# Graph layer and routed experts on one core: the second norm moved from the graph stage to the units of the first pass

## The edit

The graph stage no longer writes normed tokens. It transposes the tokens as they are before the norm and takes the logits with router weights from which their mean over the features is subtracted; the logits are then scaled by the token's reciprocal deviation and the bias is added in an operation of its own. A row has two further numbers, that scale and the shift, and the scatter of the graph stage sends 134 numbers (the token and all behind it) to a tensor `rows_1` of its own. In the expert stage each unit of the first pass is normed behind its load, one block of 128 rows on ScalarE and one on VectorE, and its scatter carries the normed token on into `rows`; units of the second pass load whole rows as before. The 7 cleared regions of the first pass are waited for ahead of the graph stage's scatters; the 8 of the second pass are cleared later and waited for ahead of the units' scatters. The second half of the outer products is scaled by ScalarE and added by one VectorE operation. The routing runs one turn earlier (LAG 6 to 5), and behind the last turn it covers two chunks, with the steps of the last norm between its operations. GpSimd subtracts the high from the raw weights in pieces of 128 columns.

```diff
-ROW = 2 * P + 4
-W_AT, NEXT_AT, TOKEN_AT = 2 * P, 2 * P + 2, 2 * P + 3
+ROW = 2 * P + 6
+W_AT, NEXT_AT, TOKEN_AT, NORM_AT = 2 * P, 2 * P + 2, 2 * P + 3, 2 * P + 4
-    LAG = 6
+    LAG = 5
+    rows_1 = nc.dram_tensor("rows_1", (NROWS, ROW - P), F32).ap()
# SyncE
             def clear(first, until):
                 for c in range(first, until):
+                    held = rows_1 if c < E - 1 else rows
+                    wide, done = held.shape[1], s_blank[0 if c < E - 1 else 1]
...
-            clear(0, 7)
+            clear(0, E - 1)
             load_x(chunk_of(6))
-            clear(7, 2 * (E - 1) + 1)
...
             for k in range(4, E):
                 store_hi(k)
+            clear(E - 1, 2 * (E - 1) + 1)
# rows_in
+                    if t.index < NU:
+                        sp.dma_start(got[:, g, :, P:ROW], rows_1[bass.ds(at, TILE)].rearrange("(p j) k -> p j k", j=BLK)).then_inc(s_got[g], 16)
+                    else:
+                        sp.dma_start(got[:, g].rearrange("p j k -> p (j k)"),
+                                     rows[bass.ds(at, TILE)].rearrange("(p j) k -> p (j k)", j=BLK)).then_inc(s_got[g], 16)
# GpSimd
-                        pool.indirect_dma_start(out=rows, ..., in_=row[:, r, b, :], ...
+                        pool.indirect_dma_start(out=rows_1, ..., in_=row[:, r, b, P:ROW], ...
-                    last = pool.tensor_tensor(w_raw[k][:, e].bitcast(F32R), w_raw[k][:, e], w_hi[k][:, e].bitcast(F32), ALU.subtract)
+                    for at in range(0, H, P):
+                        raw, hi = w_raw[k][:, e, at:at + P], w_hi[k][:, e, at:at + P]
+                        last = pool.tensor_tensor(raw.bitcast(F32R), raw, hi.bitcast(F32), ALU.subtract)
-            pool.wait_ge(s_blank, 16 * (2 * (E - 1) + 1))
+            pool.wait_ge(s_blank[0], 16 * (E - 1))
# ScalarE, a turn of the graph stage
+            def outer_terms(t):
+                    for b in range(G // 2):
+                        last = act.activation(t_out[:, b, :], ps_out[:, 1, b, :], ACT.Copy, scale=sig[:, t.slot(2), 1, 4 + b:5 + b])
-                norm2(t.back(4), t)
+                outer_terms(t.back(2))
-                copy_t(t.back(4), s_h2t_ps, s_h2t, h2T, s_logit)
-                row_weights(t.back(5))
+                copy_t(t.back(3), s_x1t_ps, s_x1t, x1T, s_logit)
+                row_weights(t.back(4))
# ScalarE, units
+            def normalised(t):
+                if t.index < NU:
+                    act.activation(got[:, g, 0, 0:P], got[:, g, 0, P:2 * P], ACT.Identity, scale=got[:, g, 0, NORM_AT:NORM_AT + 1],
+                                   bias=got[:, g, 0, NORM_AT + 1:NORM_AT + 2]).then_inc(s_unorm[0], 1)
                 gelu(unit(k))
+                if k + IN + 1 in units:
+                    normalised(unit(k + IN + 1))
# VectorE, a turn of the graph stage
+            def scaled_logits(t):
+                dve.tensor_tensor(logit[:], ps_logit, rstd[:, 1].unsqueeze(2).to_broadcast([P, G, E]), ALU.mult).then_inc(s_lsum, 1)
+            def biased_logits(t):
+                return own(dve.tensor_tensor(logit[:], logit[:], bg_s[:].unsqueeze(1).to_broadcast([P, G, E]), ALU.add))
-                times_out(4)
+                add_out()      # t_sum[:, 4:8] = t_out + t_in[:, 4:8], one operation
-                times_out(5)
-                times_out(6)
-                times_out(7)
+                    dve.tensor_copy(row[:, two.index % RING, :, NORM_AT:NORM_AT + 2].rearrange("p g r -> p r g"),
+                                    norm[:, :, 1, :]).then_inc(s_kept, 1)
# VectorE, behind the last turn
-            last_norms(chunk(CHUNKS - 1))
...
-            for k in range(CHUNKS - 3, CHUNKS):
-                last_two(chunk(k))
...
+            signed = last_two(chunk(CHUNKS - 2), last_norms)
+            last_counts(chunk(CHUNKS - 2), signed, last_norms)
...
+            signed = last_two(chunk(CHUNKS - 1), no_norms)
# VectorE, units
+            def normalised(t):
+                if t.index < NU:
+                    dve.tensor_scalar(got[:, g, 1, 0:P], got[:, g, 1, P:2 * P], got[:, g, 1, NORM_AT:NORM_AT + 1],
+                                      got[:, g, 1, NORM_AT + 1:NORM_AT + 2], ALU.mult, ALU.add).then_inc(s_unorm[1], 1)
+                if k + IN + 1 in units:
+                    normalised(unit(k + IN + 1))
# TensorE
-                transposed(two, lambda b: row[:, two.index % RING, b, 0:P], s_h2, s_h2t_ps, (s_h2t, 2, two), -1)
+                turned_rows(two)     # transposes row[:, ..., P:2 * P]
-                        last = pe.matmul(ps_logit[:, b, :], h2T[:, b, :], wg_s[:], start=True, stop=True)
+                        last = pe.matmul(ps_logit[:, b, :], x1T[:, b, :], wg_c[:], start=True, stop=True)
# unit_turned
+                if t.index < NU:
+                    for j in range(BLK):
+                        wait_turn(pe, s_unorm[j], 1, t, 1)
+                else:
+                    wait_slot(pe, s_got, 16, t, 16)
```

More of the change, by code:

```diff
@@ L192, in program @@
         ln_bits = sb("ln_bits", [P, 2, 2, G], I32)
-        rstd = sb("rstd", [P, 2, G])
-        shift = sb("shift", [P, 2, G])
+        norm = sb("norm", [P, 2, 2, G])
+        rstd, shift = norm[:, 0], norm[:, 1]
         logit = sb("logit", [P, G, E])
@@ L304, in program @@
         s_adjin = sem("adj_loaded")
-        s_blank = sem("first_rows_of_regions_cleared")
+        s_blank = [sem(f"first_rows_of_regions_of_pass{k}_cleared") for k in range(PASSES)]
         s_adjt = sem("adj_transposed")
@@ L357, in program @@
         s_got = [sem(f"unit_rows_loaded{i}") for i in range(GR)]
+        s_unorm = [sem(f"block{j}_of_unit_normalised") for j in range(BLK)]
         s_xt = sem("unit_transposed")
@@ L732, in _ @@
                 turn(chunk(k))
[L734 to L738, removed]
+            copy_t(chunk(CHUNKS - 1), s_x1t_ps, s_x1t, x1T, s_logit)
             row_weights(chunk(CHUNKS - 2))
@@ L766, in _ @@
             for k in units[:IN]:
+                normalised(unit(k))
+            for k in units[:IN]:
                 tile_hi(unit(k))
+            normalised(unit(IN))
             for k in units:
@@ L833, in turn @@
             def turn(t, before_):
-                one, mid, two, rt_, pl = t, t.back(2), t.back(3), t.back(5), t.back(LAG)
+                one, mid, two, rt_, pl = t, t.back(2), t.back(3), t.back(4), t.back(LAG)
                 norms = one.real or two.real
@@ L905, in turn @@
                 at = 0
-                for b in range(4):
+                for b in range(G // 2):
                     times_out(b)
@@ L922, in turn @@
                     masked = masks()
+                if t.index == 2:
+                    centre_router()
                 if rt_.real:
[L924 to L927, removed]
+                    biased = biased_logits(rt_)
                 if norms:
@@ L931, in turn @@
                 if rt_.real:
+                    own.sync(biased)
+                    for b in range(G):
+                        last = dve.max(top[:, b, :], logit[:, b, :])
+                    maxed = own(last)
+                if rt_.real:
                     own.sync(maxed)
                     dve.tensor_tensor(diff, top[:, :, 0], top[:, :, 1], ALU.subtract)
-                for b in range(2):
-                    find(b)
                 if norms:
@@ L941, in turn @@
                     positive_out(masked)
-                for b in range(2, 5):
+                for b in range(5):
                     find(b)
@@ new lines, in last_two @@
+                    if b in (2, 5):
+                        norms(2 + b // 3)
+                found = own(last)
+                norms(4)
+                own.sync(found)
+                i0, i1 = top_at[:, :, 0], top_at[:, :, 1]
+                dve.tensor_tensor(pair[:, 0, :], i0, i1, ALU.min)
+                dve.tensor_tensor(pair[:, 1, :], i0, i1, ALU.max)
+                paired = own(dve.tensor_tensor(rt[:, 0, :], i0, i1, ALU.is_lt))
+                norms(5)
+                own.sync(paired)
@@ L1108, in _, with __init__, __call__ @@
-            place_ranks(chunk(CHUNKS - 4))
-            place_rows(chunk(CHUNKS - 4))
-            for k in range(CHUNKS - 3, CHUNKS):
-                last_two(chunk(k))
-                if k > CHUNKS - 3:
-                    place_ranks(chunk(k - 1))
-                    place_rows(chunk(k - 1))
-                last_counts(chunk(k))
+                norms(8)
+            class LastNorms:
+                def __init__(self, t, summed):
+                    self.t, self.at = t, summed
+                def __call__(self, step):
+                    var, a, c, w, y = (ln_tmp[:, i, 1] for i in range(5))
+                    now = ln_bits[:, 1, 1].bitcast(F32)
+                    own.sync(self.at)
+                    if step == 0:
+                        ins = dve.tensor_scalar(var, stats[:, 1, :, 2], 1.0 / D, EPS, ALU.mult, ALU.add)
+                    elif step == 1:
```

(55 more changed lines are left out.)

162 lines of the change are left out of this document (78 added, 84 removed).

## The program it belongs to

```python
def reference(x, adj, ...):                       # x: 128 graphs x 128 nodes x 128 features
    h = layernorm(x)
    o = where(adj <= 0, adj, 1.0)
    gate = lambda w, b: sigmoid(h @ w + b)        # one number for each node
    msg_in  = (einsum('mn,bnd->bmd', o * adj, h) + edge_bias) * gate(gate_weight, bias_gate)
    msg_out = (einsum('mn,bnd->bmd', o.T * adj, h) + out_edge_bias) * gate(out_gate_weight, out_bias_gate)
    x = x + relu(msg_in + msg_out + h * gate(loop_gate, 0))
    xf = layernorm(x)                             # the second norm; 16384 tokens
    top_w, top_i = top_k(xf @ Wg + bg, 2)         # 8 experts, 2 for each token
    top_w = softmax(top_w)
    for e in range(8):
        h = gelu(xf @ W1[e] + b1[e])              # 128 -> 512
        out += w_dense[:, e:e+1] * (h @ W2[e] + b2[e])
    return x + out
```

## Where the time went without the edit

| what | value |
|---|---|
| median of 3 runs | 846.41 us (818.12, 846.41, 886.1) |
| the profiled execution's own time | 818.12 us |
| its span | 814.6 us, 17626 instructions |
| mean granted TensorE clock | 0.892 of full speed |
| PE busy | 694.3 us (85%) |
| DVE busy | 621.6 us (76%) |
| ACT busy | 527.9 us (65%) |
| POOL busy | 489.6 us (60%) |

### Its profile

One profiled execution on the slowest core, in us unless ns is written; L12 is line 12 of the kernel. 1 busy time (PEld: TensorE's weight loads), 2 busy tenths in 40 slices (PEclk: granted clock), 3 DMA queues, 4 the chain that ended last, 5 costly groups with the idle time before them and its releaser, 6 DMA issues.

```text
span 814.6 us, 17626 instructions
## 1 busy us (share of the span) xinstructions
PE 694.3 (85%) x4878; PEld 626.6 (77%) x4878; DVE 621.6 (76%) x2056; ACT 527.9 (65%) x1470; POOL 489.6 (60%) x469
## 2 busy tenths in 40 slices
PE   6998868697877517999989999989999998999991
PEld 4566646465655516999889899979999998999991
DVE  4898866767776644888778688867888887888881
ACT  4699777577775304767656667656677675776770
POOL 3743544453465473777657567746777775777773
PEclk9989868867785557999999999999999999999996
DMA  8999753333622125598965955537975443444310
GB/s 307 336 335 302 277 215 120 110 123 121 250 79 72 54 105 159 166 314 243 382 166 150 365 165 168 157 111 265 380 242 150 124 132 87 136 120 127 103 43 29
DMA packets 82039, 148.45 MB, mean 182 GB/s; under 512 B 32247, under 2 KB 36352, under 8 KB 81936
## 3 DMA queue, kind: packets, MB, share of 16 engines
q1 hardware_dynamic: 62576, 100.37, 39.8%
q0 software_dynamic: 18496, 46.70, 16.0%
q10 hardware_dynamic: 864, 0.21, 0.1%
HBM read 92.37 MB, written 57.23 MB: 184 GB/s over the span
## 4 chain that ended last, share of the span: by engine, by line
PE 42%; another core or an unknown queue 15%; DVE 14%; POOL 10%; issue 9%; ACT 5%; SPq 2%; DMA 2%; POOLq 0%; ACTq 0%; DVEq 0%
POOL out_dram L634 10%; PE bank L1393 6%; PE bank L1391 6%; PE bank L1403 6%; PE bank L1408 6%; PE bank L1404 5%; PE bank L1392 5%; PE bank L1419 3%; PE bank L1377 3%; DVE stats L844 2%; DVE t_sum L883 2%; PE bank L1277 2%; ACT hs L687 1%; DVE row L859 1%
## 5 line engine op out<-in xcount | busy, mean ns | idle before, releaser
L756 ACT ACTIVATE act_f<-bank,b_t 128x256 f32<-128x256 f32 x560 | 221.0, 476 | 22.5 <-PE bank L1393 9.8
L637 POOL DMA_INDIRECT rows<-row,to_row x140 | 163.6, 1169 | 93.6 <-issue 52.4
L591 POOL DMA_INDIRECT rows<-row,slot_low x128 | 129.0, 1008 | 130.4 <-DVE row L831 82.1
L634 POOL DMA_INDIRECT out_dram<-row,to_row x140 | 167.7, 1198 | 62.9 <-issue 56.7
L1228 DVE TENSOR_TENSOR act_lo<-act_f,act_hi 128x1024 fp32r<-128x1024 f32 x140 | 171.6, 1225 | 4.8
L1223 DVE CAST act_hi<-act_f 128x1024 fp32r<-128x1024 f32 x140 | 98.0, 700 | 76.0 <-ACT act_f L756 60.9
L746 ACT ACTIVATE in_hi<-bank 128x256 fp32r<-128x256 f32 x140 | 53.9, 385 | 156.6 <-PE bank L1377 130.1
L1391 PE MATMUL bank<-in_hi,w_t 128*128 128x256 f32 x376 | 115.4, 307 | 0.5 <-DMA w_t<-w_split 0.4
L1392 PE MATMUL bank<-in_lo,w_t 128*128 128x256 f32 x376 | 107.0, 285 | 0.0
L1393 PE MATMUL bank<-in_hi,w_t 128*128 128x256 f32 x376 | 106.9, 284 | 0.0
L1403 PE MATMUL bank<-act_hi,w_t 128*128 128x256 f32 x376 | 100.5, 301 | 0.4 <-issue 0.3
(11 more groups left out here) (225 smaller groups left out, 1684.0 us busy)
## 6 DMA issues: line engine op xcount, KB each, us to landing
row<-rows SPq DMA_DIRECT2D x140, 260.0 KB
w_t<-w_split SPq DMA_DIRECT2D x38, 512.0 KB
w_up<-w_split SPq DMA_DIRECT2D x18, 512.0 KB
xs<-in_x_dram SPq DMA_DIRECT2D x16, 512.0 KB
x_t<-in_x_turned_dram SPq DMA_DIRECT2D x16, 512.0 KB
rows<-ends_rep SPq DMA_DIRECT2D x15, 260.0 KB, 7.4
b_t<-in_biases_dram SPq DMA_DIRECT2D x140, 2.5 KB
rows<-row,to_row POOLq DMA_INDIRECT x140
```

Source lines behind the costliest of these rows:

```text
L591: pool.indirect_dma_start(out=rows, out_offset=bass.IndirectOffsetOnAxis(ap=slot_low[:, r, b:b + 1], axis=0), in_=row[:, r, b, :], in_offs ...
L634: pool.indirect_dma_start(out=out_rows, out_offset=at, in_=got[:, g, j, P:2 * P], in_offset=None, bounds_check=TOKENS - 1, oob_is_err=Fals ...
L637: pool.indirect_dma_start(out=rows, out_offset=at, in_=got[:, g, j, :], in_offset=None, bounds_check=NROWS - 1, oob_is_err=False).then_inc ...
L756: last = act.activation(act_f[:, s, c, :], ps_h(t, half)[:, i, :], ACT.Gelu, bias=b_t[:, w, c:c + 1])
```

## Forecast, written ahead of the run

No single engine was taken to limit the graph stage, TensorE the expert stage. Terms -8 - 8 - 2 + 2 = -16 us against a median of 846.4 give 830; the prediction was 828 us, range 796 to 856.

## Timing with the edit

Run time went up by 4.4%.

The kernel after the change takes 869.74 us in the median of twelve runs (853.84 to 891.41), beside 833.49 us for the kernel before in twelve runs (818.12 to 886.10): a ratio of 1.0435, with a 95% interval of 1.0354 to 1.0515. It is slower. The profiled execution took 855.07 us, its span is 851.5 us, 36.9 us more than before, and its mean granted clock 0.884 against 0.892.

What follows compares the result with a forecast made beforehand.

Steps and rivals of the forecast that it cites:

- its turns: Graph stage, 16 chunks: ScalarE about 2.5 us less, VectorE nearly even; credited 0.5 us a turn, 8 us in all.
- behind the last turn: End of graph stage: one routing round falls away, the last norm's chain is hidden; 8 us gained with the transposes' norm.
- lighter early traffic: First 80 us, DMA engines 90% busy and over: half-width scatters and later clears take traffic away; 2 us gained.
- lost slack: Expert stage: 70 units gain norms of about 0.4 us (ScalarE) and 0.2 us (VectorE), fitting under TensorE; 2 us charged.
- strongest way to slower: Expert stage: VectorE's added norm waits behind GpSimd's scatters, half a microsecond in 70 units, costing 35 us, ending near 865 us.

## Review

### Why the prediction was wrong

The prediction was 828 us, a gain in the graph stage of 18 us (8 in its turns, 8 behind the last turn, 2 from lighter early traffic) less 2 us of lost slack in the expert stage, set against 846.4 us, the median of three runs; twelve gave 833.5. The kernel went from 833.5 to 869.7 us, 4.35% slower (3.5 to 5.2). Point by point:

- **Expert stage, 2 us expected, some 34 measured** (+10.3 at the start, +21.0 in the first pass, +3.1 in the second, in the profiled executions): here the prediction failed. It priced the norm that each unit gained and left the form of the load unpriced, although the diff shows it: a partition's two rows, which were one run of 2,080 B, became two runs of 536 B, so that a unit's load has 256 pieces instead of 128.
- **The largest cause that the runs show is that splitting of the loads, about half of the loss.** The kernel before, with only its loads split into 256 pieces of 1,040 B and the same bytes, took 899.7 us (889.7 to 908.8) beside 832.4 (809.8 to 868.9); its passes took 281.1 and 282.2 us in place of 247.7 and 229.2, while its graph stage ended within 3.3 us of where it had been. The changed kernel with whole, contiguous rows in its first pass, twice the bytes in half the pieces, took 852.0 us in the median and 835.6 at best, where the changed kernel has 869.7 and 853.8: some 18 us of 36. That size is rough, as its four runs reach up to 867.6 us. In four kernels with narrow rows the first pass took 264 to 280 us, in the two that only made the rows whole, with the norms and without, 257 and 254. The padding that split the loads also set the rows 16 B further apart in SBUF, which no run separates from the pieces; the whole rows undo the pieces without it and point the same way.
- **How the pieces act isn't shown.** TensorE's waits for ScalarE's result grew from 11.5 us (9 times) to 32.3 us (25 times) with the first pass split and to 63.7 us (49 times) with both, and ScalarE's waits for the transposed tokens from 18.5 to 33.2 and 81.3 us. But a second pass with whole rows that took 259.5 us had the same two waits at 26.5 and 29.7 us, so they mark a slow pass and not the pieces. The loads were not late: at each of the 15 waits of over 1.3 us of ScalarE for these tokens in the changed kernel the rows had landed 3.8 us or more before. The records of what releases those waits are missing.
- **Lost slack through the norms, 2 us expected**: the runs don't show more. Without the norms the kernel with whole rows had the same best time (835.3 and 835.6 us) and a first pass 2.3 us shorter, in the changed kernel the time stayed at 868.4 us, and the spread between runs is far larger than 2 us. The norms themselves took 0.51 us on ScalarE and 0.35 on VectorE, not 0.4 and 0.2.
- **The strongest way to slower** that the prediction named, VectorE's norm waiting behind GpSimd's scatters at 35 us and an end near 865 us, has nearly the measured number by luck and is refuted: with no norm in the units at all the changed kernel took 868.4 us.
- **The start of the expert stage, not in the sum, +10.3 us.** In the changed kernel GpSimd's last scatters follow each other more closely. Before, SyncE's first four loads began at the end of a gap of 3.4 us between scatters and took 2.2 us; in the changed kernel the gap was 1.9 us and they took 11.2. With the last scatters held back until these loads had landed, and whole rows as well, they took 2.2 us and the first unit came 12.4 us behind the table of units instead of 24.9. The rows held back then came late for the units behind, so that up to the second pass only 3 us were won. That kernel took 825.5 us beside 810.7 of before on its chip. The norms don't explain it: without them the first unit came 23.7 us behind the table where there was no gap and 17.3 where it was 2.7 us.
- **Behind the last turn, 8 us expected, 12.2 measured**: right in kind, on the low side.
- **The turns, 8 us shorter expected (and 2 us for traffic), 14.7 us later at the last sum.** The mean durations were right (368 ns for the new scalings, 697 ns for the sum). What failed is the step from these durations to the turn. The loss is in the first four turns, 46.4 us before and 61.3 after. One of them lost 4 us without any scatter: the routing, one turn earlier, now falls beside GpSimd's subtractions of weights, and the added bias took 3.11 us there and 0.22 later. The two behind it, 9 us longer together, have scatters beside them, which begin at 61.9 us in place of 71.7 as the clears of the second pass moved away; VectorE is idle for 2.7 and 4.7 us in them, against 0.2 before. This reading comes from the two traces; no run held back the early scatters or the earlier routing alone. With GpSimd's subtractions in larger pieces, as before, the four turns took 56.7 us in one execution, and the last sum stood at 281.0 us against 279.0. Of the early slices that were read as 90% and over for the DMA engines, the first is at 80 to 90%.

What stays open: the path from pieces to TensorE; how the 15 us that remain with whole rows and held scatters divide between the norms, the first turns and the late rows; and the effect of the halved bytes by themselves.

### What to carry to other kernels

When a diff narrows a row or lets it land in a wider place, count the pieces of the transfer before its bytes: here fewer bytes in twice the pieces cost a TensorE-bound stage more than the arithmetic that was moved, although the rows had landed before they were used. A shorter tail moves what stood behind it against the work of the other engines, so look at what they are doing at that moment. And when work or a wait moves to an earlier turn, look at what the other engines do beside that turn.

### What the runs showed of the hardware that was not expected

- 128 more packets for each load, with the same bytes, made a kernel of 832 us one of 900. In the profiled executions its two TensorE-bound passes took 281.1 against 247.7 us and 282.2 against 229.2 (229 to 266 in the other kernels), while the DMA engines were not more loaded between 350 and 500 us (share 0.72 against 0.76).
- The Trainium skill, page "DMA: Bandwidth & Descriptors", section "Why small descriptors are slow (HBM only)", puts a fixed 32 bytes of metadata on every operation; as an estimate from that page this adds 4 KB to a unit's load of 260 KB, 1.5%, and the measured loss is far above that share.
- SyncE's issue of a load of 256 pieces takes 0.56 us in the median, one of 128 pieces 0.33 us. Beside GpSimd's scatters many of SyncE's single instructions took 0.7 us, and four loads 11.2 us; right behind a gap of 3.4 us in the scatters they took 2.2 us.
- One VectorE addition of 128x64 took 3.11 us beside eight subtractions of GpSimd and 0.22 us a turn later without them.
- VectorE shows gaps of 0.2 to 1.4 us behind its own operations in turns beside GpSimd's scatters, 1 to 5 us in most of them, and none in the turns without scatters.
- The second pass, the same work with loads of 128 pieces, took 229 to 266 us in eight executions of eight kernels. That is more than half of the spread of 818 to 886 us of the kernel before.
